# Causal attention on one core: the reciprocal of the softmax sums computed on ScalarE as exp(-ln s), with the scaling and the output product moved back in the order of the work

## What was changed

The reciprocal on VectorE is replaced by two ScalarE instructions, a logarithm of the spread sums out of the ring bank and an exponential with scale -1 in place. They form a new step "invert" 3.0 us (modelled) behind the end of the unit's values. The multiplication becomes the step "scale" at 5.0 us in place of 1.5 us, and "output" moves from 4.0 to 6.0 us. The ring bank of "spread" is released by the logarithm and no longer by the multiplication. A preload of a table set that holds both functions is placed at the head of ScalarE's program of this stage.

```diff
-            steps += [(over + 0.1, "sums", u, 0), (over + 1.5, "spread", u, 0), (over + 4.0, "output", u, 0)]
+            steps += [(over + 0.1, "sums", u, 0), (over + 1.5, "spread", u, 0), (over + 3.0, "invert", u, 0),
+                      (over + 5.0, "scale", u, 0), (over + 6.0, "output", u, 0)]
...
                 elif kind == "spread":
-                    eng.wait_ge(S["y_scaled"], u + 1)
+                    eng.wait_ge(S["logged"], u + 1)
...
             @block.scalar
             def _(act):
+                nc.scalar.preload_act_table_set("natural_log_exp_and_others")
                 act.wait_ge(S["loaded"], NLOAD)
...
+                    elif kind == "invert":
+                        u, k = n, GR[n % NG][1]
+                        act.wait_ge(S["spread"], u + 1)
+                        if u >= 1:
+                            act.wait_ge(S["y_scaled"], u)
+                        nc.scalar.activation(rec[:, 0:T * k], bank("spread", u, 0)[:, 0:T * k], ACT.Ln).then_inc(S["logged"], 1)
+                        act.wait_ge(S["logged"], u + 1)
+                        nc.scalar.activation(rec[:, 0:T * k], rec[:, 0:T * k], ACT.Exp, scale=-1.0).then_inc(S["inverted"], 1)
...
-                    elif kind == "spread":
+                    elif kind == "scale":
                         u, k = n, GR[n % NG][1]
-                        dve.wait_ge(S["spread"], u + 1)
+                        dve.wait_ge(S["inverted"], u + 1)
                         dve.wait_ge(S["sums_out"], u + 1)
                         if u >= 2:
                             dve.wait_ge(S["y_mixed"], u - 1)
-                        ch(nc.vector.reciprocal(rec[:, 0:T * k], bank(kind, n, h)[:, 0:T * k]))
                         nc.vector.tensor_tensor(YF[:, u % 2, 0:T * k], YT[:, u % 2, 0:T * k], rec[:, 0:T * k], ALU.mult).then_inc(S["y_scaled"], 1)
```

More of the change, by code:

```diff
@@ L1173, in stage_gqa @@
         names = ("loaded init wts_turned wts_out projected roped v_out parted q_copied k_copied turned turned_out scored maxed dch "
-                 "m_split m_turned m_out scored_t exped weighted sums_out spread y_scaled y_mixed x_ready").split()
+                 "m_split m_turned m_out scored_t exped weighted sums_out spread logged inverted y_scaled y_mixed x_ready").split()
         S = {n: r.sem(n) for n in names}
```

## What the kernel has to compute

```python
q = q * cos + _rotate_half(q) * sin
k = k * cos + _rotate_half(k) * sin
k = jnp.repeat(k, NREP, axis=1)
v = jnp.repeat(v, NREP, axis=1)
scores = jnp.einsum('bhtd,bhsd->bhts', q, k) / jnp.sqrt(jnp.float32(HD))
scores = jnp.where(causal[None, None], scores, jnp.float32(-1e+30))
att = jax.nn.softmax(scores, axis=-1)
y = jnp.einsum('bhts,bhsd->bhtd', att, v).transpose(0, 2, 1, 3).reshape(Bx, Tx, Cx)
x = x + y @ wo.T
```

## The kernel as it stood

| what | value |
|---|---|
| measured times, 3 runs | 3991.89, 3992.28, 3999.98 us |
| median | 3992.28 us |
| span of the profiled execution | 3983.6 us (no other time of that execution is on record) |
| attention stage, 1830 to 2560 us of the span (730 us) | TensorE busy 602.9, VectorE 540.0, ScalarE 419.8, GpSimd 23.0 us |
| granted TensorE clock in that stage | 0.92 of full speed |

### One profiled run, no edit

How to read it: one execution, slowest core, us unless ns; L and a number is a source line. 1 busy time by engine, 2 the same in 40 slices (tenths; PEclk the granted TensorE clock), 3 DMA queues, 4 the chain that set the end, 5 groups by cost and what they waited for, 6 DMA issues and landing times. The chain is left out here.

```text
span 3983.6 us, 59548 instructions
## 1 busy us (share of the span) xinstructions
PE 3170.2 (80%) x21786; PEld 1537.6 (39%) x21787; DVE 2693.7 (68%) x4547; ACT 2270.3 (57%) x4791; POOL 685.6 (17%) x680
## 2 busy tenths in 40 slices
PE   4549999999999999847888878659996898663485
PEld 4323333333333333224444434223223775552353
DVE  3629999999999999838787878324442343375496
ACT  2139999999899999834555555613332321121243
POOL 0311111111111111120000000024421000203654
PEclk9979999999999999968998989869997798866798
DMA  2041112111111111030000000153324113261112
GB/s 48 6 117 22 22 22 52 32 22 31 32 22 22 36 40 22 1 99 6 9 12 7 13 4 10 47 105 74 69 63 111 30 36 69 52 158 44 33 34 59
DMA packets 114668, 168.34 MB, mean 42 GB/s; under 512 B 67635, under 2 KB 92596, under 8 KB 106444
## 3 DMA queue, kind: packets, MB, share of 16 engines
q1 hardware_dynamic: 99764, 153.24, 17.1%
q0 software_dynamic: 5248, 5.71, 0.5%
q10 hardware_dynamic: 9393, 5.88, 0.5%
HBM read 86.55 MB, written 40.19 MB: 32 GB/s over the span
## 5 line engine op out<-in xcount | busy, mean ns | idle before, releaser
L1038 DVE TENSOR_REDUCE att_NM<-att_ring 121x1 f32<-121x1024 f32 x1088 | 1253.6, 1213 | 85.3 <-PE att_ring L878 84.5
L958 ACT ACTIVATE att_ring<-att_ring,att_NM 121x1024 f32<-121x1024 f32 x1088 | 1184.3, 1089 | 68.2 <-DVE att_NM L1038 64.4
L876 PE MATMUL att_ring<-att_q,att_k 64*121 64x512 f32 x2176 | 1142.3, 628 | 67.0 <-ACT att_ring L958 41.0
L878 PE MATMUL att_ring<-att_q,att_k 64*121 64x512 f32 x2176 | 1142.2, 628 | 0.0
L876 PEld LDWEIGHTS att_ring<-att_q,att_k 64*121 64x121 f32 x2176 | 330.3, 180 | 770.5 <-ACT att_ring L958 607.7
L1412 ACT ACTIVATE gqa_PT<-gqa_ring 121x484 f32<-121x484 f32 (+3 forms) x912 | 359.2, 450 | 197.8 <-PE gqa_ring L1339 131.3
L1456 DVE TENSOR_REDUCE gqa_NM<-gqa_ring 121x1 f32<-121x484 f32 (+1 forms) x720 | 374.8, 578 | 117.7 <-PE gqa_ring L1316 77.6
L878 PEld LDWEIGHTS att_ring<-att_q,att_k 64*121 64x121 f32 x2176 | 330.3, 180 | 0.0
L1339 PE MATMUL gqa_ring<-gqa_QS,gqa_KS 128*121 128x484 bf16 (+3 forms) x912 | 270.0, 326 | 35.9 <-ACT gqa_PT L1412 23.1
L1316 PE MATMUL gqa_ring<-gqa_KS,gqa_QS 128*121 128x484 bf16 (+1 forms) x720 | 252.5, 375 | 41.2 <-ACT gqa_PT L1412 19.1
L1796 DVE TENSOR_TENSOR moe_hh<-moe_sg,moe_p 128x484 f32<-128x484 f32 x204 | 134.1, 657 | 201.4 <-ACT moe_sg L1733 201.4
(11 more groups left out here) (459 smaller groups left out, 4778.7 us busy)
## 6 DMA issues: line engine op xcount, KB each, us to landing
moe_xw<-route_weights SPq DMA_DIRECT2D x17, 968.0 KB, 7.3
att_k<-att_k SPq DMA_DIRECT2D x32, 512.2 KB, 6.9
att_q<-att_q SPq DMA_DIRECT2D x32, 512.2 KB, 8.3
n_T<-h SPq DMA_DIRECT2D x40, 192.0 KB, 4.2
by_freq<-stu_Yf SPq DMA_DIRECT2D x32, 160.0 KB
stu_YT<-by_freq SPq DMA_DIRECT2D x8, 640.0 KB, 5.5
moe_fs<-x_moe SPq DMA_DIRECT2D x4, 1028.5 KB, 10.5
sel_X<-in_x SPq DMA_DIRECT2D x4, 1024.0 KB
```

Source lines behind the costliest of these rows:

```text
L876: nc.tensor.matmul(to[0:TT, 0:512], lo[0:64, par, TT * t:TT * t + TT], mlo[0:64, par, CK * ck:CK * ck + 512], start=True, stop=True)
L878: nc.tensor.matmul(to[0:TT, 512:1024], hi[64:128, par, TT * t:TT * t + TT], mhi[64:128, par, CK * ck + 512:CK * ck + 1024], start=True, st ...
L958: nc.scalar.activation(to[0:TT, :], to[0:TT, :], ACT.Exp, bias=NM[0:TT, turn % 2, g, ck:ck + 1], accum_out=SS[0:TT, turn % 2, g, ck:ck + 1 ...
L1038: nc.vector.tensor_reduce(NM[0:TT, turn % 2, g, ck:ck + 1], slot("score", turn, n)[0:TT, :], AX.X, ALU.max, negate=True).then_inc(S["max_r ...
```

## On the chip

The edit saved 1.3% of the run time.

| | before | after |
|---|---|---|
| median | 3992.25 us (3991.89 to 3999.98, 4 runs) | 3943.16 us (3941.42 to 3944.70, 4 runs) |
| ratio to before, 95% interval | | 0.9872 [0.9858, 0.9885] |
| span of the profiled execution | 3983.6 us | 3942.6 us (its own time 3944.42 us) |
| first start of the softmax exponential to its last | 1839.1 to 2553.6 us | 1839.2 to 2515.5 us |

The change saves 49.1 us between the medians. The two profiled executions differ by 41.0 us: that of before was a quick one (runs of the kernel before in this study lie between 3984.44 and 3999.98 us), and what made its other runs longer isn't shown. All that follows splits the 41.0 us of the traces.

The account below looks back on a forecast made before the run. No engine was taken to fill the 730 us attention stage; seven ring banks tie TensorE, VectorE and ScalarE together. Sum: 3992 - 30 (reciprocal) + 7 (held exponentials) - 4 (tables) = 3965 us, range 3942 to 3990 us.

Parts of the forecast that it names:

- Direction and mechanism: Attention stage: seven ring banks tie the engines, so VectorE's long reciprocal stops others; faster by over 0.2% at chance 0.77.
- The share of the reciprocal on the path: Attention stage, VectorE: about 55% of the 54.6 us of reciprocals lies on the path, 30 us won.
- hidden waits: ScalarE's copy of the values waits 47.2 us for VectorE's rotation; some 8 us of it counted as won.
- ScalarE's new work: Two ScalarE instructions per unit at about 0.6 us each, 24 us, mostly in ScalarE's idle time.
- holding up the exponentials: On in-order ScalarE a late spread product holds the exponentials behind it: 0.35 us per unit, 7 us.
- The later places: A later output product holds a ring bank elsewhere; nothing charged for it.
- Tables: Preloaded set stays: no further load in the attention, four fewer in the normalisation, 5 us less, about 4 on the path.
- The strongest way to the other side: Preload fails: 40 table loads, 51 us, in ScalarE's queue, ending near 4020 us; slower by over 0.2% had chance 0.12.

## Afterwards

### Why the time fell by more than was predicted

The main cause: in the kernel before, each reciprocal was a block of 3.18 us on VectorE (0.91 us for the narrow units) at a unit's end. TensorE waited for the multiplication behind it, and the rotation and the split of maxima for the next unit stood behind both in VectorE's order, with more of TensorE's work waiting on them. The change took 54.6 us of such blocks off VectorE and put 21.2 us on ScalarE. With the reciprocal replaced by a 0.66 us copy and nothing else touched, 43.6 us less of VectorE's time made the program 57 us faster, from 3990.6 to 3933.5 us. With 35 us of VectorE work put back as pieces of 0.65 us, spread over the units, it was still at 3952.5 us. So it was the block at that place that cost most of the time, and only to a lesser part VectorE's load. Whether short pieces at the same place would do better wasn't tried.

The prediction had this step by step:

- **Direction and mechanism.** It said that a long instruction on VectorE stops the other engines through the shared ring of banks, and that taking it off makes the kernel faster. That held. The forecast gain was 27 us (3965 us, with a range of 3942 to 3990), and the medians gave 49; the measured 3943.2 us lies at the very edge of that range.
- **The share of the reciprocal on the path: the step that failed.** It took 30 of the 54.6 us, 55%: the 22.2 us for which TensorE is listed as waiting for the multiplication, and 8 us for hidden waits, which it looked for behind ScalarE's copy of the values. With the copy in place of the reciprocal, 43.6 us less on VectorE shortened the attention stage by 53.0 us: 37.1 us of TensorE's pauses (85% of 43.6) and 15.9 us of its busy time. Of the pauses 21.0 us were the listed ones. Another 16 us were hidden: 10.1 us in the wait for the split of the next unit's maxima (13.6 to 3.5 us), which the prediction hadn't looked at, 4.1 us behind the copy of the values, and smaller ones. The list of waits names only the last releaser, and the split had stood behind the reciprocal. TensorE's longest pauses at the boundaries, put down to ScalarE's exponentials, were not part of it: 54.9 us in all before and 54.3 us with the copy.
- **The clock: a term that was missing.** From before to the changed kernel TensorE's pauses in the stage shrank by 25.7 us, and its busy time by 12.8 us for the same products. The granted clock stood low, at 1.2 GHz, for 92 us in place of 116. After a pause at a boundary the products ran at 0.61 us each in place of 0.37. A third of the stage's gain came by this way, and the prediction had nothing for it.
- **ScalarE's new work.** The prediction put 24 us of instructions there; 21.2 us were measured. It charged 7 us for holding up the exponentials. That was too low: the changed kernel took 3943.2 us, 9.7 us more than the copy alone, although it wins back 3.0 us in the normalisation behind and has one VectorE instruction per unit less. So by the medians the inversion on ScalarE cost 12.7 us or more. In the trace TensorE's pauses behind the exponentials and the logarithm together grew from 54.9 to 69.9 us.
- **The net of the two was luck.** 30 less 7 us is 23 us, near the 25.7 us by which TensorE's pauses shrank, because a gain that was put too low met a cost that was put too low. What the sum then lacked in the stage was mostly the clock's 12.8 us.
- **The later places.** It charged nothing for the later output product. With the output moved alone, reciprocal left on VectorE, the kernel took 4005.8 us, 15 us slower than before, with TensorE's pauses the same (120.8 against 121.1 us) and its clock in the stage at 0.90 in place of 0.92. With the inversion on ScalarE and everything at the old places it took 3940.9 us, which can't be told from the 3943.2 us of the full change. So the order contributed no measurable gain. Charging nothing was right for the change as made; beside the reciprocal on VectorE it would have been wrong.
- **Tables.** It expected the preloaded set to stay, no further load in the attention, and four fewer behind it, worth about 4 us. The trace shows just that, and the normalisation is 3.0 us shorter. The strongest way to the other side was priced at 4020 us, if the table set did not stay; with the preload taken out the kernel loads 40 tables of 1.283 us in the attention stage and takes 4009.7 us. That is near the price, but again by errors that offset each other: the loads were counted at 51 us, and leaving out the preload cost 66.5 us, while the gain was put too low. The preload decides between faster and slower. The Trainium skill, ScalarE: Activation LUTs, section "Table sets: the hidden batching unit", says that a logarithm followed by an exponential takes one table load, since one set holds both. The trace agrees only with the preload (one load for 20 pairs); without it each of the 20 pairs takes two.

Of the 49.1 us between the medians the traces carry 41.0; the rest is between single executions and no cause for it was shown.

### What to carry to other kernels

When engines are coupled by a shared ring of buffers and each works in a fixed order, a long instruction at a stage's seam is priced by following the chain that leads from it to the next work of every engine, not by adding up the waits that name it. Look at everything that stands behind it in its own queue: here the 22.2 us that named the instruction's result were joined by 16 us that named others. The same work in short pieces elsewhere cost about half its busy time here, where the blocks had cost more than theirs. And a pause with a long name in the list need not be part of it: a chain can come earlier as a whole and keep its last pause. When a matrix engine's pauses change, count its busy time too, for its clock may move with them: a third of the stage's gain came that way here.

### What the runs showed of the hardware

- A reciprocal on VectorE of 128x484 numbers takes 3.18 us where a copy of the same tile takes 0.66 us and a multiplication 0.66 us. The Trainium skill, VectorE: DVE Perf Modes, section "First, the fixed hardware budget", says that the reciprocal is an iterative divide with a repeat count of 8; the trace shows a factor of 4.8 in time against the copy. Logarithm and exponential on ScalarE took 0.57 and 0.61 us on this tile.
- TensorE's clock did not follow the sum of the pauses alone: with 121 us of pauses in both kernels, the stage's granted clock was 0.92 in one order and 0.90 in the other, worth 15.8 us of busy time. The clock could stay low through full work: in the kernel with the later output product it was at 0.50 from 2555 to 2570 us, with TensorE busy for all 15 us, after a stretch of 5 us in which it had been busy for 2.34.
- A table load stood in ScalarE's line for 1.283 us, and the activation behind it began within 0.02 us of its end.
